# GpSimd's differences of an image's first tile wait for the mask of the image before

### Which function is being tuned?

```python
s = 0.5 * (|horizontal [-1,0,1] gradient| + |vertical [-1,0,1] gradient|) + 0.5 * |v|
sp = mean of s over each 32 x 32 patch
ranks = argsort(argsort(-sp, axis=channels))
out = x + v * (ranks < 128)
```

### Which lines change?

GpSimd's part of the first tile of images 1 to 3 waits for `mask_ready` before its first operation, and takes the order of the other tiles. ScalarE does the `a` and `v` steps first, then `k`, and after it the steps on GpSimd's differences.

```diff
-ORDER_AFTER_RANKING = "a0 h0 v0 h5 a1 h2 v1 h1 a2 h3 a3 h4 v2 a4 a5 h7 a6 v3 a7 k k d p6 p7 h6 v4".split()
+ORDER_AFTER_RANKING = "a0 v0 a1 a2 v1 a3 a4 v2 a5 a6 v3 a7 k k d h0 h5 h2 h1 p6 h3 h4 h7 p7 h6 v4".split()
...
-            def differences_during_ranking(tile, image):
-
-                pool.wait_ge(ring_loaded[0], 16 * LOOPED * image)
-                for w in (0, 5, 2, 1, 3, 4):
+            def differences_after_ranking(tile, image):
+
+                pool.wait_ge(mask_ready, image)
+                for w in (0, 5, 2, 1):
+                    inner_across(tile, ring[0], w)
+                inner_down(tile, ring[0], 6)
+                for w in (3, 4):
                     inner_across(tile, ring[0], w)
                 columns_at_edge(tile, ring[0], 0)
                 inner_across(tile, ring[0], 7)
-                pool.wait_ge(mask_ready, image)
-                inner_down(tile, ring[0], 6)
                 inner_down(tile, ring[0], 7)
                 inner_across(tile, ring[0], 6)
...
-                    differences_during_ranking(tile, image)
+                    differences_after_ranking(tile, image)
```

### What does the profiler show before the change?

How to read it: one execution, slowest core, us unless ns; L and a number is a source line. 1 busy time by engine, 2 the same in 40 slices (tenths; PEclk the granted TensorE clock), 3 DMA queues, 4 the chain that set the end, 5 groups by cost and what they waited for, 6 DMA issues and landing times.

```text
span 2167.5 us, 16905 instructions
## 1 busy us (share of the span) xinstructions
PE 1421.8 (66%) x3528; PEld 696.8 (32%) x3528; DVE 1542.9 (71%) x2286; ACT 1637.4 (76%) x2613; POOL 1390.2 (64%) x925
## 2 busy tenths in 40 slices
PE   6888888668777777668877777668777777400000
PEld 3443444334333333334333333333333333200000
DVE  7777777688777787788877777788877777672322
ACT  5888888689889998789988898699888899500000
POOL 7888888648777777657776777658777777400000
PEclk9999889879988999779888898789988899655555
DMA  7633446139999999789999999879999999499999
GB/s 310 271 155 155 164 193 262 78 155 406 428 430 431 432 431 432 322 354 414 430 429 429 431 432 432 357 326 414 431 432 433 430 431 407 187 395 429 433 429 388
DMA packets 41236, 776.46 MB, mean 358 GB/s; under 512 B 4576, under 2 KB 4576, under 8 KB 4576
## 3 DMA queue, kind: packets, MB, share of 16 engines
q1 hardware_dynamic: 41184, 775.96, 84.7%
HBM read 507.51 MB, written 268.44 MB: 358 GB/s over the span
## 4 chain that ended last, share of the span: by engine, by line
DMA 47%; ACT 21%; issue 13%; PE 9%; DVE 5%; DVEq 2%; POOL 1%; SPq 1%; ACTq 1%; POOLq 0%
DMA again<-in_x_dram 36%; ACT again L587 9%; DMA out_dram<-ring 7%; ACT thrown L637 6%; PE vertical L507 4%; DMA ring<-in_x_dram 4%; PE vertical L509 4%; ACT vertical L624 2%; ACT scratch L618 2%; DVEq L665 1%; DVE largest L874 1%; ACT down_dve L613 1%; DVE ring L932 1%; ACT across L631 1%; PE rank_bank L559 1%
## 5 line engine op out<-in xcount | busy, mean ns | idle before, releaser
L507 PE MATMUL vertical<-ring,plus 128*128 128x512 f32 (+1 forms) x1200 | 685.5, 656 | 327.3 <-ACT vertical L624 327.3
L271 POOL TENSOR_TENSOR across<-ring 128x960 f32<-128x960 f32 x480 | 855.5, 1809 | 59.6 <-ACT across L631 51.8
L695 DVE TENSOR_REDUCE sums<-across 128x1 f32<-128x960 f32 x424 | 476.3, 1141 | 303.0 <-POOL across L271 303.0
L509 PE MATMUL vertical<-ring,minus 128*128 128x512 f32 (+1 forms) x1200 | 652.2, 628 | 0.0
L674 DVE BATCH_NORM_STATS2 stats<-ring 128x6 f32<-128x512 f32 x960 | 589.3, 677 | 21.6 <-DMA ring<-in_x_dram 10.2
L637 ACT ACTIVATE thrown<-ring,record 128x1024 bf16<-128x1024 f32 x480 | 546.8, 1139 | 6.5 <-DVE record L681 0.8
L279 POOL TENSOR_TENSOR scratch<-ring 128x960 f32<-128x960 f32 x120 | 266.7, 2222 | 388.5 <-ACT scratch L618 364.5
L587 ACT ACTIVATE again<-again,coef 128x1024 f32<-128x1024 f32 x360 | 416.1, 1227 | 91.8 <-DMA again<-in_x_dram 91.8
L507 PEld LDWEIGHTS vertical<-ring,plus 128*128 128x128 f32 x1200 | 245.2, 216 | 612.7 <-ACT vertical L624 365.6
L624 ACT ACTIVATE vertical<-vertical 128x960 f32<-128x960 f32 x320 | 303.9, 950 | 113.4 <-PE vertical L509 112.7
L509 PEld LDWEIGHTS vertical<-ring,minus 128*128 128x128 f32 x1200 | 256.6, 214 | 307.4 <-issue 307.4
(11 more groups left out here) (97 smaller groups left out, 1054.2 us busy)
## 6 DMA issues: line engine op xcount, KB each, us to landing
ring<-in_x_dram SPq DMA_DIRECT2D x66, 4096.0 KB, 21.7
again<-in_x_dram SPq DMA_DIRECT2D x94, 2048.0 KB, 15.0
out_dram<-again SPq DMA_DIRECT2D x94, 2048.0 KB, 18.2
out_dram<-ring SPq DMA_DIRECT2D x10, 4096.0 KB, 38.9
kept<-in_x_dram SPq DMA_DIRECT2D x7, 4096.0 KB, 23.5
out_dram<-kept SPq DMA_DIRECT2D x8, 2048.0 KB, 6.5
out_dram<-kept SPq DMA_DIRECT2D x3, 4096.0 KB, 33.1
ring<-in_x_dram SPq DMA_DIRECT2D x4, 1024.0 KB, 7.8
```

The lines of the kernel that those rows point to most:

```text
L271: nc.gpsimd.tensor_tensor(across[slot][:], xs[:, w, :, 2:], xs[:, w, :, 0:PATCH - 2], ALU.subtract)\
L507: nc.tensor.matmul(v[:, first:end], plus[:], xs[:, first + 2 * PATCH:end + 2 * PATCH], start=True, stop=False)
L509: done = nc.tensor.matmul(v[:, first:end], minus[:], xs[:, first:end], start=False, stop=True)
L695: nc.vector.tensor_reduce(sums[r][:, INNER_ACROSS, w:w + 1], across[slot][:], AX.XY, ALU.add, apply_absolute_value=True).then_inc(across_f ...
```

### How fast was the old version?

| what | value |
|---|---|
| median of three runs | 2165.85 us |
| profiled execution, its time / its span | 2169.2 / 2167.5 us |
| busy share: PE, DVE, ACT, POOL | 66%, 71%, 76%, 64% |
| chain that ended last, largest shares | DMA 47%, ACT 21%, issue 13%, PE 9%, DVE 5%, POOL 1% |
| the chain's largest line | DMA again<-in_x_dram 36% |
| DMA in the slices around the second ranking (867 to 975 us) | 322 and 354 GB/s, later 414 to 432 |
| L874 MAX8, 64 of them, min/median/max | 419/420/422 ns |
| POOL columns at the edges of tile 0 (927.28 to 929.57 us), four operations | 0.95, 0.95, 0.25, 0.25 us |
| ACT's waits at 905 to 985 us | 9.44 us for v0, 0.97 for coef, 2.33 and 0.65 for POOL |

### What did the forecast say?

DMA was taken to bound the kernel between rankings, and tile 0's end on ScalarE and GpSimd at a ranking. Losing 1.5 to 2.5 us three times, partly absorbed, gave 2165.9 + 4.5, about 2170.5 us, between 2159 and 2180.

### Faster or slower?

The edit cost 0.62% of the run time.

| kernel | median us | ratio to before, 95% interval |
|---|---|---|
| before | 2165.85 (2165.50 to 2167.34, 4 runs) | |
| changed | 2180.32 (2177.70 to 2180.92, 4 runs) | 1.0062 [1.0048, 1.0076] |

The change costs 14.5 us, or 4.8 us in each of the three rankings that have a next image. The profiled execution of the changed kernel took 2180.92 us, with a span of 2179.2 us; that of the kernel before took 2169.2 us, 3.4 us more than its median.

The account below looks back on a forecast made before the run.

Parts of the forecast that it names:

- GpSimd and VectorE collide in the scoring, and each ranking comes about 5 us sooner without that: Scoring: VectorE's small operations stretch beside GpSimd's first differences, 7.6 against 2.5 us; mask and coefficients about 5 us sooner, three times.
- The rounds of max gain nothing: VectorE's rounds of max in a ranking: no gain from the change, since MAX8 takes 420 ns everywhere.
- Tile 0 ends 1.5 to 2.5 us later: Next image's first tile, second ranking: ScalarE ends it at 962 instead of 959.5 us; 1.5 to 2.5 us lost three times.
- VectorE's statistics of tile 1 fall some 7 us behind and catch up within two tiles, at no cost: After a ranking: VectorE's tile 1 statistics wait for the edges, some 7 us behind, caught up in idle time within two tiles.
- Some of it is absorbed: Whole kernel: of 1.5 to 2.5 us lost three times, some is absorbed, leaving 4.5 us on top of 2165.9.

### Why the prediction missed the size

The prediction was 2170.5 us, slower, between 2159 and 2180. The measured 2180.3 us lies on the forecast side, 0.3 us above the top of the range, and the loss is 14.5 us where 4.5 were forecast.

**The main cause of the loss is ScalarE's new order: its reads of GpSimd's differences of the next image's first tile (tile 0) now stand behind the multiplication of the kept tile.** Seven reads, about 0.99 us each, moved there. Ahead of the multiplication they had filled time in which ScalarE has to wait for the coefficients; in the second ranking it now idles for 5.1 us there, and before for 1.0. Behind it they hold up GpSimd, which has four slots: it waits 5.7 us until ScalarE has read the first, and its other operations for the tile then take 11.4 us, in which ScalarE waits for it three times, 3.4 us in all. The way from the first multiplication to the load of tile 3, which waits until tile 0 is analysed, went from 17.4 to 24.9 us. That is 7.5 us three times, 22.4 us. The earlier coefficients give back 4.7 us three times, 14.0 us, and the way from the load of tile 3 to that of tile 4 adds 2.7 us three times, 8.2 us. These three stretches, from the scoring to the first multiplication, from there to the load of tile 3, and from there to the load of tile 4, make +16.6 us together.

GpSimd's late start isn't what lengthens the middle one: with GpSimd's first four differences made during the scoring, and all else as in the changed kernel, it was 24.9 us all the same, and the kernel took 2188.9 us. GpSimd's own order changed too (`p6` now comes ahead of `h3`, `h4` and the edges); no run separates this from ScalarE's order, but in both of these kernels GpSimd had been idle behind `p6` for 5.7 us or more when ScalarE's read let it go on.

- *GpSimd and VectorE collide in the scoring, and each ranking comes about 5 us sooner without that.* Right about the collision, and in part lucky with the number. From the first scoring operation to the first multiplication it went from 36.0 to 31.3 us, 4.7 us on average. The end of the collision is worth more than 5 us: up to the rounds of max VectorE gains 5.0 us in the second ranking, from which the forecast was read, and 6.4 and 6.5 us in the two others. But GpSimd's differences now start at the mask, beside VectorE's operations for the coefficients (the second takes 1.89 us and not 0.28), and from the end of the rounds to the first multiplication it takes 6.8 us and not 5.5. The prediction had put nothing for this new collision. With GpSimd waiting only until the scores are written, and all orders as they were, the first stretch was 30.1 us and the kernel took 2147.5 us, 17.9 us less than before; so the gain does reach the end three times when nothing is moved behind the mask.
- *The rounds of max gain nothing.* Right. From the start of the copy that opens the rounds to that of the operation behind them (L870 to L879 before, L871 to L880 after) it is 18.27 us at the second ranking in both kernels.
- *Tile 0 ends 1.5 to 2.5 us later.* Right in mechanism, a little small: +7.5 us behind the coefficients less 4.7 us ahead of them is 2.8 us on average, 8.4 us in all. The steps had given 2.5 us; nothing was named for the lower bound of 1.5. Putting VectorE's statistics first in the changed kernel leaves just this loss, and that kernel took 2173.0 us, 7.7 us more than before.
- *VectorE's statistics of tile 1 fall some 7 us behind and catch up within two tiles, at no cost.* This is the step that failed. Counted from the start of the scoring, the statistics began 9.5 to 11.1 us later than before (in the second ranking at 49.0 and not 39.5 us). The lag was made up: from the load of tile 4 to that of tile 5 it is 26.3 us in both kernels, at the second ranking. But it was not free. The mean of tile 1 stands in TensorE's queue ahead of tile 1's vertical differences and waits for the statistics. TensorE began the differences 3.7 us after it could have, and ScalarE, which takes its steps in a fixed order, waited 2.6 to 2.7 us for the first of them in each ranking. From the load of tile 3 to that of tile 4 it was 29.3 instead of 26.5 us. With the statistics put ahead of the edge sum the wait was gone and the kernel took 2173.0 instead of 2180.3 us; the same edit in the kernel before changed nothing (2165.7 us).
- *Some of it is absorbed.* Hardly: the three stretches add up to 16.6 us by the traces, and 14.5 us were measured. With the statistics first they add up to 8.4 us, and 7.7 were measured.

What stays open is the difference between the sum of the three stretches and the time. The spans of the two profiled executions differ by 11.7 us, so outside these stretches the changed kernel was 4.9 us shorter: 1.2 us before the first scoring, 1.4 us in all between the rankings, and 2.3 us after the last of these stretches. No run shows whether that is an effect of the change; the profiled execution of the kernel before was itself 3.4 us slower than its median.

### What carries over to other kernels?

Give an engine a rest only for as long as the collision lasts, and look at what its work will run beside afterwards. With a wait until the scores were written this kernel became 17.9 us faster; with a wait until the mask, and the consumer's order bent to fit, 14.5 us slower. When work is moved behind an event, look at what the consumer did with the time ahead of it, and count that as lost too. A lag that an engine can catch up on is free only if no other engine's queue has an instruction that waits for it ahead of work that is due.

### What did the hardware show?

A small VectorE operation with two tensor inputs, or with a tensor and constants, takes about as long as one of GpSimd's differences when it runs beside them. With 128 x 16 elements both kinds took 0.17 to 0.18 us alone and 1.67 us beside them (a difference takes about 1.75 us from one to the next); MAX8 (0.42 us) and the sums by tensor_reduce (1.10 to 1.15 us) took the same time beside them as alone. The Trainium skill, "SBUF — State Buffer", section "Who interferes with whom", says that VectorE operations with two inputs in SBUF (beside a GpSimd operation that reads SBUF), and tensor_scalar in its two-port modes, share a port with GpSimd that one of them holds for a whole instruction, while tensor_reduce never contends; the trace agrees, with 1.67 against 0.17 us for the first two and 1.10 to 1.15 us either way for the last.

Unexpected was that such a wait can last for more than one instruction. In the changed kernel with the statistics first, one of VectorE's 64 differences of 128 x 960 took 6.19 us where it takes 1.16 alone and the others took at most 4.3; VectorE's and GpSimd's timeline of that kernel:

```profile
971.85 6.19 DVE L689 TENSOR_TENSOR down_dve<-ring 128x960 f32<-128x960 f32 x1
```

```profile
969.50 3.55 POOL L271 TENSOR_TENSOR across<-ring 128x960 f32<-128x960 f32 x2
972.99 0.96 POOL L287 TENSOR_TENSOR edges<-ring 128x224 f32<-128x224 f32 x1
973.89 0.97 POOL L289 TENSOR_TENSOR edges<-ring 128x224 f32<-128x224 f32 x1
974.79 0.27 POOL L292 TENSOR_TENSOR edges<-ring,record 128x32 f32<-128x32 f32 x1
975.00 0.28 POOL L293 TENSOR_TENSOR edges<-ring,record 128x32 f32<-128x32 f32 x1
975.21 1.81 POOL L271 TENSOR_TENSOR across<-ring 128x960 f32<-128x960 f32 x1
```

GpSimd ran six instructions back to back until 977.02 us, and VectorE's ended 1.02 us later, at 978.04. It seems to have got its turn only in GpSimd's next pause, though in the scoring the small operations did get in between two differences. What decides that stays open.
